# Key projection, gated key and key moved forward in the attention loop, from the fourth group on

## The chip, the cores and the metric

The kernel runs on one core of a Trainium2 chip. A core has five engines with instruction streams of their own: TensorE (matrix products, results into PSUM), VectorE, ScalarE (activations), GpSimd and SyncE (here: issuing transfers). They meet only at semaphores. The metric is the device time of one execution in microseconds, the median of several runs.

## The reference

The input x has 8 sequences of 1024 tokens with 128 numbers each. The output is x + attention(xn) + experts(xn), where xn is x normalised per token. Cut to what matters here:

```python
xn = layer_norm(xn, g, b)                       # attention half
q, k, v = split(xn @ qkv_w + qkv_b, 3)
k = k * sigmoid(xn @ gate_w + gate_b)
q = elu(q) + 1.0
k = elu(k) + 1.0
attn = einsum('btd,bsd->bts', q, k) * tril      # linear attention, no softmax
out = einsum('bts,bsd->btd', attn, v) / (sum(q * cumsum(k, 1)) + 1e-6)
# expert half: Sinkhorn gates over 8 experts, the two best, relu(x wg) * (x wp) @ wo
```

## The kernel before

The 8192 tokens are 64 tiles of 128. Attention works on groups of four tiles (512 tokens): NG = 16 groups, two per sequence. Within a sequence the keys and values of the tiles that are done are kept as a running state of 128 x 129 numbers, so that a tile needs scores only against itself (`scores`, masked), and the state for all earlier tiles. Even groups begin a sequence, so their first tile has no state to multiply with; odd groups end one, so their last tile adds none.

The kernel runs in three phases: normalisation and routing logits (to about 45 us), attention with the routing of tokens to pairs of experts worked in between (to 172 us), and two passes over the expert products (to the end).

For one group n of attention the engines do the following, in PSUM bank numbers of the code:

- TensorE: `project(n, "g")` (gate, L1521), `project(n, "k")` (key, L1529), `project(n, "q")` (query, L1535). From group 5 (SPLIT) on each projection is three products of rounded and remainder parts (L1517 to L1519), before that one plain product (L1516). `score(n)` (L1636) multiplies keys and queries tile by tile, `turn_key(n)` (L1644) turns the keys into token order, `add_state(n, c)` (L1572) adds tile c to the running state in bank 5, and `out_chunk(n, c)` (L1554 with the scores, L1557 with the state) gives the output of tile c.
- ScalarE: `tanh_gate` (L702, th), `save_kt` (L723, the turned keys into ktok), `round_z` (L741), `save_state(n, c)` (L733, the running state out of bank 5), `exp_query` (L708, eq), `exp_key` (L714, ek) and `relu_key` (L717, rk).
- VectorE: `finish(n)` (L999 to L1007, the division by the denominator and the sum into the row), `mask(n)` (L993), `gate_key(n)` (L969, kg, from th and the key projection), `query(n)` (L975, qp, from eq and the query projection), `key(n)` (L980, kp, from ek and rk), `divide_z` (L989), `divide_expert` (L1340), and small steps on one partition that build the tables of the expert passes, hung into the groups by `BEFORE_QUERY` and `BEFORE_KEY`.
- GpSimd scatters each finished tile's rows to the experts' order in memory (L592), when `row_done` says so; SyncE loads expert weights behind `o_ready`.

The order is written out by hand, engine by engine; nothing plans it. Every engine runs its instructions in the order written, so one that waits for a semaphore holds up all behind it. The loop of the change runs over n = EARLY = 3 to 15, and in its round n works on group n while it prepares group n + 1 (rounds 3 to 14). Waits that matter: `score(n)` waits for kp and qp of group n and for the mask of group n - 1, `add_state(n, 0)` for ktok, each `add_state` for the copy of the state before it, `out_chunk(n, 0)` for the mask, `gate_key` for th and the key projection, `exp_key` for kg. In the loop's round TensorE has this order (L1705 to L1727):

```python
project(n + 1, "g"); score(n); turn_key(n); project(n + 1, "k")
add_state(n, 0); project(n + 1, "q"); add_state(n, 1)
out_chunk(n, 0); out_chunk(n, 1); add_state(n, 2)
out_chunk(n, 2); add_state(n, 3); out_chunk(n, 3)
```

Of the kernel before, what the change touches and what calls it, by code (L numbers as in the profile page):

```python
# [22 lines left out]
def sparse_block_kernel(nc, x, qkv_w, qkv_b, gate_w, gate_b, ln_g, ln_b,  # L23
# [8 lines left out]
    NG = NT // G  # L32
# [56 lines left out]
    with ExitStack() as ctx:  # L89
# [254 lines left out]
        def z_high(n):  # L344
            return group(n % 2, z_split)
# [4 lines left out]
        def bank_q(n):  # L350
            return 1 if n <= EARLY else 2
# [268 lines left out]
        def _(act):  # L620
# [83 lines left out]
            def exp_query(n):  # L704
                act.wait_ge(q_ready, n + 1)
                if n > 0:
                    act.wait_ge(qp_done, n)
                act.activation(eq[:], psum[:, bank_q(n), :], ACT.Exp, bias=minus_one[:]).then_inc(eq_done, 1)  # L708

            def exp_key(n):  # L710
                act.wait_ge(kg_done, n + 1)
                if n > 0:
                    act.wait_ge(kp_done, n)
                act.activation(ek[:], kg[:], ACT.Exp)  # L714

            def relu_key(n):
                act.activation(rk[:], kg[:], ACT.Relu).then_inc(ek_done, 1)  # L717
# [69 lines left out]
            for n in range(EARLY, NG):  # L787
                ahead = n + 1 < NG
                if ahead:
                    tanh_gate(n + 1)  # L790
                save_kt(n)
                if not ahead:
                    act.wait_ge(route_dve, TABLES_STEP)
                    expert = pack_reader(mybir.EngineType.Activation)
                    first_expert = expert(0, 0)
                    act.wait_ge(w_divided, E - 1)
                if SPLIT <= n + 2 < NG:
                    round_z(n + 2)
                save_state(n, 0)
                if ahead:  # L800
                    exp_query(n + 1)
                else:
                    copy_first(0)
                save_state(n, 1)
                if ahead:
                    exp_key(n + 1)
                else:
                    copy_first(1)
                save_state(n, 2)
                if ahead:  # L810
                    relu_key(n + 1)
                save_state(n, 3)
                if n in SPLIT_AFTER:
                    round_expert(SPLIT_AFTER[n])
                if n == NG - 2:
                    round_expert(E - 2)
# [29 lines left out]
            for a in range(2):  # L846
# [5 lines left out]
                for i in range(-2, NE - 1):  # L852
                    n = n0 + i
# [15 lines left out]
        def _(dve):  # L869
# [94 lines left out]
            def gate_key(n):  # L964
                dve.wait_ge(th_done, n + 1)
                dve.wait_ge(k_ready, n + 1)
                if n > 0:
                    dve.wait_ge(ek_done, n)
                dve.scalar_tensor_tensor(kg[:], th[:], 1.0, psum[:, 1, :], ALU.add, ALU.mult).then_inc(kg_done, 1)  # L969

            def query(n):
                dve.wait_ge(eq_done, n + 1)
                if n >= 2:
                    dve.wait_ge(o_ready, n - 1)
                dve.scalar_tensor_tensor(qp[:, n % 2].rearrange("p g t -> p (g t)"), eq[:], 1.0, psum[:, bank_q(n), :],  # L975
                                         ALU.min, ALU.max).then_inc(qp_done, 1)

            def key(n):
                dve.wait_ge(ek_done, n + 1)
                dve.scalar_tensor_tensor(kp[:, n % 2].rearrange("p g t -> p (g t)"), ek[:], 1.0, rk[:],  # L980
                                         ALU.min, ALU.add).then_inc(kp_done, 1)
# [9 lines left out]
            def mask(n):  # L991
                dve.wait_ge(a_ready, n + 1)
                dve.tensor_tensor(scores[:, n % 2], psum[:, 4, :].rearrange("p (g t) -> p g t", g=G),  # L993
                                  causal[:].unsqueeze(1).to_broadcast([P, G, P]), ALU.mult).then_inc(a_masked, 1)
# [239 lines left out]
            def save_bounds():  # L1234
                dve.wait_ge(o_ready, EARLY + 1)
                dve.wait_ge(route_pe, PE_WIDE)
                link(dve.tensor_copy(bounds[:].rearrange("o w a k -> o (w a k)"), psum[0:1, 7, WIDE]))
# [113 lines left out]
            for n in range(EARLY, NG):  # L1351
                if n < NG - 1:
                    finish(n - 1)
                else:
                    finish_half(1)
                if n == EARLY + 1:
                    save_bounds()
                mask(n)
                if n == EARLY:
                    pair_bounds()  # L1360
                    divide_projections()
                if n + 1 < NG:
                    gate_key(n + 1)
                    if SPLIT <= n + 2 < NG:
                        divide_z(n + 2)
                    if n - 1 in SPLIT_AFTER:
                        divide_expert(SPLIT_AFTER[n - 1])
                    if n in BEFORE_QUERY:
                        BEFORE_QUERY[n]()
                    query(n + 1)  # L1370
                    if n in BEFORE_KEY:
                        BEFORE_KEY[n]()
                    key(n + 1)
            divide_expert(E - 2)
            for c in range(G):
                finish_last(c)
# [35 lines left out]
            for a in range(2):  # L1412
# [3 lines left out]
                for i in range(-2, NE - 1):  # L1416
                    n = n0 + i
# [11 lines left out]
        def _(pe):  # L1429
# [83 lines left out]
            def project(n, what):  # L1513
                def product(target, w):
                    if n < SPLIT:
                        return pe.matmul(target, w_in[:, w], group(n), start=True, stop=True)  # L1516
                    pe.matmul(target, w_high[:, w], z_high(n), start=True, stop=False)  # L1517
                    pe.matmul(target, w_low[:, w], z_high(n), start=False, stop=False)
                    return pe.matmul(target, w_high[:, w], z_low(n), start=False, stop=True)  # L1519

                if what == "g":  # L1521
                    if n == SPLIT:
                        pe.wait_ge(projections_divided, 1)
                    if n >= SPLIT:
                        pe.wait_ge(z_divided, n - SPLIT + 1)
                    if n > 0:
                        pe.wait_ge(th_done, n)
                    product(psum[:, 0, :], WG).then_inc(g_ready, 1)
                if what == "k":  # L1529
                    if n > EARLY + 1:  # L1530
                        pe.wait_ge(kg_done, n)
                    elif n > 0:
                        pe.wait_ge(qp_done, n)
                    product(psum[:, 1, :], WK).then_inc(k_ready, 1)
                if what == "q":  # L1535
                    if n <= EARLY:
                        pe.wait_ge(kg_done, n + 1)
                    elif n == EARLY + 1:
                        pe.wait_ge(route_dve, PLACED_STEP)
                    else:  # L1540
                        pe.wait_ge(qp_done, n)
                    product(psum[:, bank_q(n), :], WQ).then_inc(q_ready, 1)
# [85 lines left out]
            def score(n):  # L1628
                pe.wait_ge(kp_done, n + 1)
                pe.wait_ge(qp_done, n + 1)  # L1630
                if n == EARLY:
                    pe.wait_ge(route_dve, PLACED_STEP)
                if n > 0:
                    pe.wait_ge(a_masked, n)
                for c in range(G):
                    last = pe.matmul(psum[:, 4, c * P:(c + 1) * P], kp[:, n % 2, c, :], qp[:, n % 2, c, :],  # L1636
                                     start=True, stop=True)
                last.then_inc(a_ready, 1)
# [64 lines left out]
            for n in range(EARLY, NG):  # L1703
                ahead = n + 1 < NG
                if ahead:  # L1705
                    project(n + 1, "g")
                score(n)
                turn_key(n)
                if not ahead:
                    for c in range(G):  # L1710
                        add_state(n, c)
                        out_chunk(n, c)
                    turn_row(0)
                    turn_row(1)
                    continue
                project(n + 1, "k")
                add_state(n, 0)
                project(n + 1, "q")
                add_state(n, 1)
                out_chunk(n, 0)  # L1720
                out_chunk(n, 1)
                add_state(n, 2)
                if n == EARLY:
                    route_wide()
                out_chunk(n, 2)
                add_state(n, 3)
                out_chunk(n, 3)  # L1727
# [46 lines left out]
            for a in range(2):  # L1774
# [6 lines left out]
                for i in range(-2, NE - 1):  # L1781
                    n = n0 + i
# [29 lines left out]
```

## Time and profile before

| | us |
|---|---|
| median of 3 runs | 364.75 |
| lowest, highest | 364.55, 364.95 |
| span of the profiled execution | 365.3 |
| TensorE busy in it | 331.2 |
| VectorE busy | 268.4 |
| GpSimd busy | 268.1 |
| ScalarE busy | 236.1 |

The times of runs are those of executions on the chip; the span is that of one further execution, taken by the hardware profiler, from its first instruction to its last. The page gives no other time of that execution. Busy shares are averages over the three phases, which have different limits; the attention loop of the change lies between some 86 and 172 us of the span. In a timeline or a chain, each row starts with the time from the span's start and a length, both in us; x2 means two instructions merged. A plain float32 product shows as two passes, so one `add_state` is "x2" and the scores of a group are "x8". Matmuls are pipelined: their rows overlap in a timeline, while the chain shows the time by which each moves the end.

### The profile page before, as it was taken

The page shows a single profiled execution, that of the slowest core. Times are in us where ns is not written, and L with a number is a line of the kernel's source. Part 1 is how long each engine was busy: PE and PEld are TensorE (multiplying, and loading weights), DVE is VectorE, ACT ScalarE, POOL GpSimd, SP SyncE. Part 2 cuts the span into 40 slices and gives each one's busy share as a digit, 9 for nine tenths or more (in the row PEclk, how much of TensorE's full clock was granted, in tenths as well). Part 3 has the DMA queues.
Part 4 walks back from the last instruction along what each step waited for, and adds up shares of the span by engine and source line. Part 5 has one row for each costly group of instructions (what it writes and reads, how often), then busy time and mean ns, then how long its engine had stood idle before and what let it go on. Part 6 is the DMA issues. An engine that isn't in the chain of part 4 may idle for free.

```text
span 365.3 us, 8755 instructions
## 1 busy us (share of the span) xinstructions
PE 331.2 (91%) x2560; PEld 301.9 (83%) x2560; DVE 268.4 (73%) x726; ACT 236.1 (65%) x437; POOL 268.1 (73%) x364
## 2 busy tenths in 40 slices
PE   0788989879999999998999999999999999999980
PEld 0678748647888888876999999999899999999970
DVE  3898889998988888887576676567666667667640
ACT  2669854323767667566777775788677777777530
POOL 3496999975777776557577777777777777777773
PEclk9999999987999999999999999999999999999995
DMA  6999999999344342348599987617665565572110
GB/s 172 255 295 336 333 334 307 290 297 275 121 145 146 105 145 89 117 115 249 164 318 377 346 246 203 173 54 194 187 196 158 151 172 164 150 225 74 50 39 5
DMA packets 64189, 70.97 MB, mean 194 GB/s; under 512 B 6002, under 2 KB 59006, under 8 KB 64144
## 3 DMA queue, kind: packets, MB, share of 16 engines
q1 hardware_dynamic: 54016, 48.70, 49.0%
q0 software_dynamic: 8672, 21.19, 16.0%
q10 hardware_dynamic: 1456, 0.53, 0.7%
q8 instruction: 22, 0.36, 0.4%
q14 instruction: 23, 0.19, 0.2%
HBM read 28.54 MB, written 43.04 MB: 196 GB/s over the span
## 4 chain that ended last, share of the span: by engine, by line
PE 75%; DVE 12%; DMA 3%; issue 3%; POOL 2%; SPq 2%; ACT 2%; POOLq 0%; ACTq 0%; DVEq 0%
PE psum L1765 17%; PE psum L1750 8%; PE psum L1752 8%; PE psum L1751 8%; PE psum L1572 4%; PE psum L1654 4%; PE psum L1636 4%; DMA rows<-in_L_attn_x 3%; PE psum L1463 3%; PE psum L1516 2%; POOL out L614 2%; PE psum L1740 2%; PE psum L1554 2%; PE psum L1557 2%; PE psum L1519 2%
## 5 line engine op out<-in xcount | busy, mean ns | idle before, releaser
L592 POOL DMA_INDIRECT by_lower<-rows,slot_u x64 | 64.4, 1006 | 28.7 <-issue 18.4
L614 POOL DMA_INDIRECT out<-rows x70 | 68.9, 985 | 21.4 <-issue 16.5
L1750 PE MATMUL psum<-xT_high,w_now 128*128 128x256 f32 x256 | 77.1, 301 | 1.9 <-DVE xT_low L1387 1.1
L1765 PE MATMUL psum<-w_expert,hT 128*128 x560 | 75.4, 276 | 1.0 <-DVE hT L1396 0.7
L825 ACT ACTIVATE w_now<-w_split 128x1024 fp32r x63 | 66.7, 1059 | 14.7 <-PE psum L1752 14.7
L1751 PE MATMUL psum<-xT_low,w_now 128*128 128x256 f32 x256 | 71.6, 280 | 0.0
L1752 PE MATMUL psum<-xT_high,w_now 128*128 128x256 f32 x256 | 71.5, 279 | 0.0
L603 POOL DMA_INDIRECT by_upper<-rows x58 | 57.2, 987 | 17.7 <-issue 11.6
L1400 DVE TENSOR_TENSOR hT<-relu,psum 128x512 f32<-128x512 f32 x64 | 44.0, 688 | 35.5 <-ACT relu L844 18.0
L1765 PEld LDWEIGHTS psum<-w_expert,hT 128*128 128x128 f32 x560 | 68.7, 191 | 1.4 <-issue 1.3
L844 ACT ACTIVATE relu<-psum 128x512 f32<-128x512 f32 x64 | 38.2, 598 | 22.0 <-PE psum L1752 21.9
L1750 PEld LDWEIGHTS psum<-xT_high,w_now 128*128 128x128 f32 x256 | 48.2, 188 | 2.5 <-issue 2.5
L1751 PEld LDWEIGHTS psum<-xT_low,w_now 128*128 128x128 f32 x256 | 48.8, 191 | 0.0
L1752 PEld LDWEIGHTS psum<-xT_high,w_now 128*128 128x128 f32 x256 | 48.1, 188 | 0.0
L1408 DVE SCALAR_TENSOR_TENSOR rows<-psum,rows 128x128 f32<-128x128 f32 x128 | 39.5, 346 | 9.7 <-PE psum L1765 3.6
L555 POOL TENSOR_SCALAR rows<-rows,r1p,base_off 128x128 f32<-128x128 f32 x64 | 35.1, 564 | 0.1
L1387 DVE TENSOR_TENSOR xT_low<-psum,xT_high 128x256 fp32r<-128x256 f32 x64 | 27.1, 424 | 8.1 <-ACT xT_high L834 4.2
L1572 PEld LDWEIGHTS psum<-lv,ktok 128*128 128x128 f32 x112 | 17.9, 190 | 14.8 <-ACT ktok L723 7.7
L1572 PE MATMUL psum<-lv,ktok 128*128 128x129 f32 x112 | 26.0, 314 | 1.9 <-ACT state L733 0.9
L1654 PE MATMUL psum<-ident,rows 128*128 128x128 f32 x128 | 25.3, 273 | 0.0
L834 ACT ACTIVATE xT_high<-psum 128x256 fp32r<-128x256 f32 x64 | 23.5, 369 | 2.0 <-PE psum L1654 2.0
L1554 PE MATMUL psum<-lv,scores 128*128 128x129 f32 x128 | 24.5, 285 | 0.0
(277 smaller groups left out, 660.3 us busy)
## 6 DMA issues: line engine op xcount, KB each, us to landing
by_lower<-blank SPq DMA_DIRECT2D x1, 10140.0 KB, 34.4
by_upper<-blank SPq DMA_DIRECT2D x1, 10062.0 KB
rows<-by_upper SPq DMA_DIRECT2D x32, 258.0 KB, 3.0
rows<-by_lower SPq DMA_DIRECT2D x26, 260.0 KB, 4.3
rows<-in_L_attn_x SPq DMA_DIRECT2D x8, 512.0 KB, 9.8
lead_row<-by_lower SPq DMA_DIRECT2D x6, 260.0 KB
out<-rows POOLq DMA_INDIRECT x70, 2.5
w_expert<-in_L_ffn_wg SPq DMA_DIRECT2D x8, 128.0 KB, 2.5
```

Source lines behind the costliest of these rows:

```text
L592: pool.indirect_dma_start(by_lower, bass.IndirectOffsetOnAxis(ap=slot_u[:, t:t + 1], axis=0), rows[:, t, :], None)\
L603: pool.indirect_dma_start(by_upper, bass.IndirectOffsetOnAxis(ap=row(n)[:, k, SLOT_UP:SLOT_UP + 1].bitcast(U32), axis=0), row(n)[:, k, 0:R ...
L614: pool.indirect_dma_start(out_rows, bass.IndirectOffsetOnAxis(ap=row(n)[:, k, TOKEN:TOKEN + 1].bitcast(U32), axis=0), row(n)[:, k, BASE], ...
L825: act.activation(w_now[:, n % 2, :], w_split[:, bass.ds(number, 1), 0:4 * FF].rearrange("p a f -> p (a f)"), ACT.Copy).then_inc(w_copied, 1)
L1400: dve.tensor_tensor(hT[:, n % 3].rearrange("p f t -> p (f t)"), relu[:, n % 2], psum[:, 2 * (n % 2) + 1, :], ALU.mult).then_inc(h_done, 1)
L1408: dve.scalar_tensor_tensor(target, psum[:, 4 + n % 2, k * D:(k + 1) * D], row(n)[:, k, by:by + 1], target, ALU.mult, ALU.add)\
L1572: pe.matmul(psum[:, 5, 0:D1], ktok[:, c, :], lv[:, n * G + c, V1], start=(cb == 0), stop=True, skip_group_check=True).then_inc(s_ready, 1)
L1654: last = pe.transpose(turned_to(n)[:, k * P:(k + 1) * P], row(n)[:, k, Z], ident[:])
L1750: pe.matmul(target, high, x_high, start=True, stop=False)
L1751: pe.matmul(target, high, x_low, start=False, stop=False)
L1752: last = pe.matmul(target, low, x_high, start=False, stop=True)
L1765: last = pe.matmul(psum[:, 4 + n % 2, k * D:(k + 1) * D], hT[:, n % 3, f, k * P:(k + 1) * P], weights, start=(f == 0), stop=(f == FB - 1))
```

## The change

Three orders change, each in rounds 3 to 14 of the loop. On TensorE the key projection of group n + 1 comes straight behind its gate projection and ahead of `score(n)`, instead of behind `turn_key(n)`. On VectorE `gate_key(n + 1)` comes ahead of `mask(n)`, and `key(n + 1)` ahead of `query(n + 1)`; the small steps of `BEFORE_QUERY` now stand ahead of the key and those of `BEFORE_KEY` ahead of the query. On ScalarE `exp_key`, `relu_key` and `exp_query` take the places of `exp_query`, `exp_key` and `relu_key` between the copies of the state. All instructions and all waits stay the same.

```diff
--- before.py
+++ after.py
@@ -798,17 +798,17 @@
                     round_z(n + 2)
                 save_state(n, 0)
                 if ahead:
-                    exp_query(n + 1)
+                    exp_key(n + 1)
                 else:
                     copy_first(0)
                 save_state(n, 1)
                 if ahead:
-                    exp_key(n + 1)
+                    relu_key(n + 1)
                 else:
                     copy_first(1)
                 save_state(n, 2)
                 if ahead:
-                    relu_key(n + 1)
+                    exp_query(n + 1)
                 save_state(n, 3)
                 if n in SPLIT_AFTER:
                     round_expert(SPLIT_AFTER[n])
@@ -1355,22 +1355,23 @@
                     finish_half(1)
                 if n == EARLY + 1:
                     save_bounds()
+                if n + 1 < NG:
+                    gate_key(n + 1)
                 mask(n)
                 if n == EARLY:
                     pair_bounds()
                     divide_projections()
                 if n + 1 < NG:
-                    gate_key(n + 1)
                     if SPLIT <= n + 2 < NG:
                         divide_z(n + 2)
                     if n - 1 in SPLIT_AFTER:
                         divide_expert(SPLIT_AFTER[n - 1])
                     if n in BEFORE_QUERY:
                         BEFORE_QUERY[n]()
-                    query(n + 1)
+                    key(n + 1)
                     if n in BEFORE_KEY:
                         BEFORE_KEY[n]()
-                    key(n + 1)
+                    query(n + 1)
             divide_expert(E - 2)
             for c in range(G):
                 finish_last(c)
@@ -1704,6 +1705,7 @@
                 ahead = n + 1 < NG
                 if ahead:
                     project(n + 1, "g")
+                    project(n + 1, "k")
                 score(n)
                 turn_key(n)
                 if not ahead:
@@ -1713,7 +1715,6 @@
                     turn_row(0)
                     turn_row(1)
                     continue
-                project(n + 1, "k")
                 add_state(n, 0)
                 project(n + 1, "q")
                 add_state(n, 1)
```

## Rows read from the trace of the kernel before

**Rows 1.** The page's first part: busy time, share of the span, number of instructions.

```profile
PE 331.2 (91%) x2560; PEld 301.9 (83%) x2560; DVE 268.4 (73%) x726; ACT 236.1 (65%) x437; POOL 268.1 (73%) x364
```

**Rows 2.** Who waited for whom, 86 to 168 us: total us, times, longest.

```profile
ACT ktok L723 <- PE psum L1644: 10.9, 12, 1.4
...
PEld psum L1572 <- ACT ktok L723: 5.3, 12, 0.7
...
PEld psum L1636 <- DVE kp L980: 4.2, 8, 0.8
```

**Rows 3.** Chain of waits inside the attention loop, 100 to 128 us: start, us, what.

```profile
115.03 0.44 PE psum L1644 x4
...
116.17 0.47 PE psum L1572 x2
...
117.35 0.22 PE psum L1572 x2
...
118.47 0.33 PE psum L1572 x2
...
119.72 0.70 DVE kp L980
...
120.47 1.16 PE psum L1636 x8
...
124.89 0.49 PE psum L1572 x2
```

**Rows 4.** Timeline of TensorE, last two groups: start, us, instruction, idle before and releaser.

```profile
161.47 0.60 PE L1644 MATMUL psum<-ident,kp 128*128 128x128 f32 x4
...
167.00 1.16 PE L1636 MATMUL psum<-qp,kp 128*128 128x128 f32 x8 [0.31 <-DVE kp L980]
167.99 0.60 PE L1644 MATMUL psum<-ident,kp 128*128 128x128 f32 x4
169.28 0.49 PE L1572 MATMUL psum<-lv,ktok 128*128 128x129 f32 x2 [0.69 <-ACT ktok L723]
```

**Rows 5.** Chain of waits of the whole run, around groups 3 and 4.

```profile
87.42 0.89 PE psum L1636 x8
88.75 0.86 PE psum L1516 x2
89.92 0.86 PE psum L1516 x2
94.14 1.00 PE psum L1636 x8
```

**Rows 6.** Timeline of ScalarE, groups 7 and 8.

```profile
118.13 0.63 ACT L714 ACTIVATE ek<-kg 128x512 f32<-128x512 f32 x1
118.82 0.28 ACT L733 ACTIVATE state<-psum 128x129 f32<-128x129 f32 x1
119.00 0.62 ACT L717 ACTIVATE rk<-kg 128x512 f32<-128x512 f32 x1
...
123.28 0.28 ACT L733 ACTIVATE state<-psum 128x129 f32<-128x129 f32 x1
123.99 0.69 ACT L708 ACTIVATE eq<-psum,minus_one 128x512 f32<-128x512 f32 x1 [0.43 <-PE psum L1519]
```

**Rows 7.** Timeline of VectorE, groups 13 and 14.

```profile
158.51 0.18 DVE L1324 CAST row_tile<-rA 1x76 int32<-1x76 f32 x1
...
159.73 0.69 DVE L980 SCALAR_TENSOR_TENSOR kp<-ek,rk 128x512 f32<-128x512 f32 x1
...
164.71 0.69 DVE L975 SCALAR_TENSOR_TENSOR qp<-eq,psum 128x512 f32<-128x512 f32 x1 [0.55 <-ACT eq L708]
...
166.25 0.69 DVE L980 SCALAR_TENSOR_TENSOR kp<-ek,rk 128x512 f32<-128x512 f32 x1
```

**Rows 8.** Two stretches: width, busy us by engine, granted TensorE clock, DMA share, GB/s.

```profile
83.00:87.40 4.40, 4.40 (x19) 3.64 (x19) 4.19 (x10) 0.28 (x1) 1.20 (x4) 0.56 1.14 260
167.00:170.00 3.00, 2.31 (x18) 2.08 (x18) 2.08 (x6) 0.82 (x3) 2.39 (x3) 1.00 0.86 241
```

## The prediction

> **What bounds the kernel now.** I read the page's busy shares first: TensorE leads at 91% [rows 1]. Then I listed who waits for whom inside the stretch in which the attention loop runs (86 to 168 us). TensorE's weight loads stand still there for two things that come back in all or most groups: the keys in token order (ktok, 12 waits, 5.3 us) and the finished key kp at the scores (8 waits, 4.2 us) [rows 2]. Then I followed one group in the chain of waits [rows 3]. The reader is to see that TensorE's own work is nearly the whole of a group and that a few short waits are the rest. Behind the loop TensorE's expert matmuls and then GpSimd's output stores make up the chain; all of them are released by what the loop finishes, so I take a shift of the loop's end to pass through one to one.
>
> Let t(n) be the moment when TensorE has finished turning the keys of group n. Before the change t(3) is 88.75 (the next matmul starts there) and t(4) is 94.14 + 1.00 + 0.44 = 95.58 [rows 3, 5]; t(14) is 161.47 + 0.60 = 162.07 and t(15) 167.99 + 0.60 = 168.59 [rows 4]. So the ten groups between t(4) and t(14) take 6.65 us each, and the last 6.52.
>
> **What the change moves on TensorE.** Nothing is added or removed; each of 12 groups keeps its instructions, and no DMA changes its place in a queue. The key projection of group n+1 leaves its place between turn_key(n) and add_state(n, 0) and goes ahead of score(n).
>
> In its old place it filled a wait. The turn ends at 115.03 + 0.44 = 115.47, the projection runs to 116.17, and add_state starts right there [rows 3]: the copy of the turned keys on ScalarE was ready just then. What TensorE does without that filling stands in the same trace: group 15 has no projection, and there the turn ends at 168.59 and add_state starts at 169.28 after 0.69 us of idling for ktok, and takes 0.49 [rows 4]. The same first add_state takes 0.47 in group 7 [rows 3], so its slow start is paid in both orders. The projection's 0.70 us was therefore free, and afterwards it is paid in front of the scores, while the 0.69 us stays as an idle gap. TensorE runs its matmuls in order: behind the waiting add_state(n, 0) are the query projection, the other states and all outputs of the group.
>
> **What it takes away.** Two waits. First, score(n) waited for the key: kp starts at 119.72 and the scores at 120.47 take 1.16 us [rows 3], against 0.89 where nothing was late [rows 5]. With 0.70 us of projection in front, the query, which is now the last to come, has that much more time. Second, exp_query stood between the first two state copies on ScalarE, and in even groups add_state 2 waited for the second copy (it starts late, at 124.89, with 0.27 us more than the 0.22 of an undisturbed one [rows 3]). Now exp_key stands there, whose input is ready long before.
>
> **One group afterwards**, from t(n), all from [rows 3, 4] with the score's 0.89 from [rows 5]: wait 0.69, add_state 0.49, query projection 0.71 (from 116.17 + 0.47 to 117.35), add_state 0.22, two outputs 0.90 (from 117.35 + 0.22 to 118.47), add_state 0.22, two outputs 0.90, gate and key projection 1.41, scores 0.89, turn 0.44: 6.87 us. An even group has one output matmul fewer and one state more, at the same price. That is a floor as long as the copy of ktok takes what it takes, and it is 0.22 over the 6.65 of before.
>
> Is something late on top? With t(8) = 120.47 + 1.16 + 0.44 = 122.07 [rows 3], ScalarE starts state copy 0 at 123.28 - 122.07 = 1.21 behind t; the next activation starts 0.18 after a state copy, and a state copy 0.69 after an activation (118.13 to 118.82 to 119.00 [rows 6]). So exp_key starts at 1.39, copy 1 at 2.15 (behind its add_state), relu_key at 2.33 (done by 2.95), copy 2 at 3.04, exp_query at 3.22, done at 3.91 (0.69 [rows 6]). Add_state 2 comes at 2.77 and finds copy 1 done (2.15 + 0.28 = 2.43). Add_state 3, in even groups only, comes at 3.43 and finds copy 2 at 3.32, only 0.11 earlier; where the data comes late such a load costs 0.27 more [rows 3]. I cannot see how much of that shows: bounds 0 and 0.27 in five groups. I take 0.13, the middle, because the margin lies between the two cases. VectorE: key at 3.0 to 3.7, query at 3.95 to 4.65; the scores come at 4.14 + 1.41 = 5.55. So the query has 0.9 us to spare. The gate product, which waits for th and the key projection, now stands ahead of the mask, with the split of z and the key queued behind; TensorE's first output waits for the mask. That output comes 0.69 + 0.49 + 0.71 + 0.22 = 2.11 after t, and the mask, even behind a gate product that starts only with the scores' end at t - 0.44, ends by 0.94. I cost this move at nothing; the cover is 1.2 us, and a delay beyond it would count in full.
>
> **The two ends of the loop.** Group 3: the projection of group 4 is still the plain one, 0.86 us [rows 5], and score(3) did not wait before, so t(3) moves by +0.86. From t(3) to t(4): wait 0.69, add_state 0.49, query projection 0.86, then what TensorE did from 89.92 + 0.86 = 90.78 to the gate projection at 94.14 - 0.71 = 93.43 (2.65, less 0.1, my guess at what a late second copy costs there as in even groups), gate and key 1.41, scores and turn 1.33: 7.33 against 6.83, so +0.50. Group 14: before, the half finish stood between query and key and the key at 166.25 released score(15) [rows 7]. Query, finish half and key keep their lengths, but the query is last, behind exp_query: key 3.0 to 3.69, finish half to 4.54 (166.25 - 164.71 = 1.54, less 0.69 for the query), query to 5.23, scores 5.28 plus 1.60 with the turn: 6.88 against 6.52, so +0.36. If only exp_query set it, -0.25.
>
> **The sum.** 0.86 + 0.50 + 10 x 0.22 + 5 x 0.13 + 0.36 = 4.57; I take off 0.3 because 1.41 for two projections and 0.90 for two outputs are roundings upward of 0.70 and 0.89: +4.3. The profiled execution has a span of 365.3, 0.55 above the median of 364.75; the differences are added to the median: 364.75 + 4.3 = 369.05, forecast 369.0. Ends: low 0.86 + 0.4 + 1.9 - 0.25 = +2.9; high 0.86 + 0.6 + 2.2 + 5 x 0.27 + 0.36 + 0.3 = +5.7. Its own range is 367.6 to 370.5.
>
> **Rivals.**
> Faster: the wait for ktok is not paid in full. The period is 6.18 plus the wait, and it equals 6.65 at a wait of 0.47; below that the change gains. If the copy were as hidden as now, the ten groups would gain 4.7 and, with +1.4 at the start and nothing at the end, the time would be 361.4. For it speaks that the score's wait goes (4.2 us in the loop [rows 2]); against it the 0.69 of group 15 [rows 4] and that ScalarE idled for the turn 12 times [rows 2], so the copy already starts at once and cannot come sooner. 0.09.
> No change: the wait comes out near 0.47 and the ends cancel: 364.7. 0.07.
> Slower still: VectorE or ScalarE makes the scores or states late again. The longest tables between key and query take 1.22 (158.51 to 159.73 [rows 7]): key to 3.69, tables to 4.91, query to 5.60 against 5.55, no slack at all. If the even groups keep their whole state wait and a few groups get a late score (0.3 each), +2 more: 371.0. 0.14.
> The clock: the granted clock was 0.56 at 83.0 to 87.4, between the 1.2 and 2.4 GHz levels, where TensorE had just come out of thin routing work, but 1.00 at 167 to 170 with group 15's gap in it [rows 8]. If short gaps in every group dropped it to 0.56 in half of the groups, 6.18 x 0.8 x 6 = 30 more, some 399. 0.02. The Trainium skill, "TensorE: Matmul & The Clock Gate", section "A second HAM failure mode: psum-queue depth-cycling", has TensorE's clock oscillate between both levels when it idles briefly between groups of matmuls every iteration. That would make of this change the 399 of the clock rival; the trace, with 1.00 through such a gap, so far does not bear it out.
>
> **How the numbers follow.** Forecast 0.68, slower still 0.14, clock 0.02, no change 0.07, faster 0.09. About 0.2% (0.7 us) is what a measurement of this kernel tells from no change. Slower 0.84, same 0.07, faster 0.09. The range 366.4 to 371.3 takes in the forecast's own and most of the slower rival.
>
> **What would show it.** In the profile after: an idle time of about 0.69 us before the first add_state of each of 12 groups, released by ktok, in total some 8 us where [rows 2] have 5.3; no wait of the scores for kp; t(4) to t(14) near 69 us instead of 66.5. It is wrong if the period is 6.65 or less, if the scores still wait for the query, or if the granted clock falls in the loop.

## The result, and the profile after

Four executions of the changed kernel took 369.6 us in the median, four of the kernel before on the same chip 364.85; the ratio is 1.0115 (95% interval 1.0082 to 1.0147), so the change costs some 4.2 us (3.0 to 5.4) where 4.3 was forecast. A second measurement, beside the experiments below, gave 1.0127 (1.0080 to 1.0174).

Single executions of the kernel before differ by up to some 6 us, and the slowest of them show the lowest mean granted clock (0.969 and 0.970). In some of the profiled ones the granted clock falls ahead of the loop: from 78 to 86 us it is 0.63 in the one of before ([rows 8] have 0.56 in a part of it) and 1.00 in the one after, so their spans, 365.3 and 367.3, are not compared with each other. What I compare below is a piece of the loop in which the granted clock is 1.00 in both: t(4) to t(14), the ten groups of the prediction.

The first part of the page after, to compare with [rows 1]:

```profile
PE 325.0 (88%) x2560; PEld 300.9 (82%) x2560; DVE 267.4 (73%) x726; ACT 236.2 (64%) x437; POOL 268.5 (73%) x364
```

TensorE's busy time fell by 6 us, while the span grew. In part that is the clock, since the lower one before the loop made products longer (a plain projection took 1.32 us there, against 0.86 in [rows 5]). The ten groups alone, t(4) to t(14), have no such difference (columns as in [rows 8]):

```profile
94.30:163.89 69.59, 62.56 (x430) 55.19 (x430) 56.64 (x160) 45.66 (x100) 46.81 (x47) 1.00 0.36 118
```

TensorE is idle for 69.59 - 62.56 = 7.03 us of them. The waits of the loop after (86 to 173 us, columns as in [rows 2]) say on what:

```profile
ACT ktok L723 <- PE psum L1645: 21.1, 13, 2.9
...
PEld psum L1573 <- ACT ktok L723: 12.0, 13, 0.9
PE psum L1573 <- ACT ktok L723: 8.9, 13, 0.7
...
PEld psum L1637 <- issue: 1.7, 2, 1.1
```

The key no longer holds the scores: what were 8 waits, 4.2 us, of the scores' weight loads for kp has gone from the list, and 2 waits put down to "issue" are left. The wait for ktok has grown from 5.3 to 12.0 us on the weight loads, and TensorE's matmuls themselves, which in [rows 2] have no such row, now idle 13 times for ktok, 8.9 us in all; ten times 0.69, and 0.16 at one of the scores, are the idle time of the ten groups. (The prediction set its "some 8 us" beside the 5.3 of the weight loads; what answers to it is the 8.9 of the matmuls.) The chain of waits of the whole run has the copy on it now, which it passed by in [rows 3]:

```profile
113.82 0.89 PE psum L1637 x8
115.19 0.60 ACT ktok L723
115.84 0.49 PE psum L1573 x2
120.66 0.89 PE psum L1637 x8
```

In each group the chain goes from the scores and the turn to ScalarE's ktok and back. One group in TensorE's timeline (columns as in [rows 4]):

```profile
111.49 0.49 PE L1573 MATMUL psum<-lv,ktok 128*128 128x129 f32 x2
...
114.55 0.60 PE L1645 MATMUL psum<-ident,kp 128*128 128x128 f32 x4
115.84 0.49 PE L1573 MATMUL psum<-lv,ktok 128*128 128x129 f32 x2 [0.69 <-ACT ktok L723]
...
117.97 0.39 PE L1573 MATMUL psum<-lv,ktok 128*128 128x129 f32 x2
```

The turn ends at 115.15 and add_state 0 starts at 115.84 after 0.69 us: the same gap as in group 15 of [rows 4], where there had never been a projection to fill it. The first row, 111.49, is the fourth add_state of the even group before it: 0.49 us long instead of the 0.39 of the last row, behind a state copy on ScalarE (timeline; the last fence is the same add_state in the chain of waits from 100 to 128 us):

```profile
110.44 0.62 ACT L717 ACTIVATE rk<-kg 128x512 f32<-128x512 f32 x1
111.16 0.28 ACT L733 ACTIVATE state<-psum 128x129 f32<-128x129 f32 x1
```

```profile
111.57 0.41 PE psum L1573 x2
```

Copy 2 starts at 111.16, when relu_key is through, and is done at 111.44, 0.05 before the row of the add_state. In the chain that add_state moves the end by 0.41 us instead of 0.22.

The turn's rows of groups 3 and 4, and those of 14 and 15 with the scores ahead of them, give t(n) after; they answer to [rows 4, 5]. A group's time is from its t to the next one, so an even group begins with the turn of an even n:

```profile
86.39 0.60 PE L1645 MATMUL psum<-ident,kp 128*128 128x128 f32 x4
...
93.70 0.60 PE L1645 MATMUL psum<-ident,kp 128*128 128x128 f32 x4
```

```profile
162.33 1.13 PE L1637 MATMUL psum<-qp,kp 128*128 128x128 f32 x8 [0.16 <-issue]
163.29 0.60 PE L1645 MATMUL psum<-ident,kp 128*128 128x128 f32 x4
...
169.16 1.13 PE L1637 MATMUL psum<-qp,kp 128*128 128x128 f32 x8 [0.97 <-issue]
170.13 0.60 PE L1645 MATMUL psum<-ident,kp 128*128 128x128 f32 x4
```

| | before | predicted | after |
|---|---|---|---|
| t(3) to t(4) | 6.83 | 7.33 | 94.30 - 86.99 = 7.31 |
| odd group, without 13 | 6.59 to 6.60 | 6.84 to 6.87 | 6.81 to 6.83 |
| even group | 6.63 to 6.66 | 0.13 more than odd | 7.01 to 7.03 |
| group 13 | 6.88 | as the odd ones | 7.22 |
| t(4) to t(14) | 66.5 | 69.05 | 163.89 - 94.30 = 69.59 |
| t(14) to t(15) | 6.52 | 6.88 | 170.73 - 163.89 = 6.84 |

Both scores with a wait put down to "issue" waited for the query. For score(14), VectorE's timeline shows it behind the longest tables:

```profile
159.71 0.69 DVE L980 SCALAR_TENSOR_TENSOR kp<-ek,rk 128x512 f32<-128x512 f32 x1 [0.93 <-ACT rk L717]
160.33 0.30 DVE L1324 CAST row_tile<-rA 1x76 int32<-1x76 f32 x1
...
161.54 0.69 DVE L975 SCALAR_TENSOR_TENSOR qp<-eq,psum 128x512 f32<-128x512 f32 x1
```

The tables start at 160.33, the query ends at 162.23, the scores start at 162.33; group 13 took 7.22 us. It was the longest of the ten before the change too, with 6.88 us. Score(15) starts at 169.16, 0.1 us behind a query that stands behind the half finish.

### The profile page after: what moved, and what is told of

Read it like the earlier page. It is cut to its first block, busy times and chain, and to the rows that moved or that the text cites. A ratio compares the mean times of both kernels' runs of the same rounds, so it can differ in the third digit from the quotient of the medians.

```text
span 367.3 us, 8750 instructions
## 1 busy us (share of the span) xinstructions
PE 325.0 (88%) x2560; PEld 300.9 (82%) x2560; DVE 267.4 (73%) x726; ACT 236.2 (64%) x437; POOL 268.5 (73%) x364
## 4 chain that ended last, share of the span: by engine, by line
PE 74%; DVE 15%; ACT 2%; issue 2%; POOL 2%; DMA 2%; POOLq 0%; SPq 0%; DVEq 0%
PE psum L1766 17%; PE psum L1751 8%; PE psum L1752 8%; PE psum L1753 8%; PE psum L1573 4%; PE psum L1655 4%; PE psum L1637 3%; PE psum L1555 3%; PE psum L1558 3%; PE psum L1464 3%; DVE stats L910 3%; ACT ktok L723 2%; POOL out L614 2%; PE psum L1741 2%; PE psum L1518 2%
## 5 line engine op out<-in xcount | busy, mean ns | idle before, releaser
L592 POOL DMA_INDIRECT by_lower<-rows,slot_u x64 | 65.4, 1021 | 30.5 <-issue 18.1
L1573 PE MATMUL psum<-lv,ktok 128*128 128x129 f32 x112 | 24.5, 301 | 9.9 <-ACT ktok L723 8.9
L723 ACT ACTIVATE ktok<-psum 128x512 f32<-128x512 f32 x16 | 9.5, 597 | 24.8 <-PE psum L1645 24.8
L733 ACT ACTIVATE state<-psum 128x129 f32<-128x129 f32 x56 | 15.6, 279 | 15.0 <-PE psum L1573 12.3
```

Source lines behind the costliest of these rows:

```text
L592: pool.indirect_dma_start(by_lower, bass.IndirectOffsetOnAxis(ap=slot_u[:, t:t + 1], axis=0), rows[:, t, :], None)\
L1573: pe.matmul(psum[:, 5, 0:D1], ktok[:, c, :], lv[:, n * G + c, V1], start=(cb == 0), stop=True, skip_group_check=True).then_inc(s_ready, 1)
```

## The experiments

Theory A: the loss is TensorE idling for ktok, since nothing fills the wait any more. Theory B: TensorE's order is harmless and the new orders on VectorE or ScalarE cost. Each of the eight kernels was timed beside the kernel before on the same chip, four on one chip and four on another. TensorE's groups, from the ends of the turns in each trace. Group 13, with the longest tables, is in the second column, but four rows of the third leave it out (6.88 before, 7.23 changed, 7.05 with two copies, 7.74 with the longer gap):

| kernel | t(4) to t(14) | odd, even group | ratio to before (95%) |
|---|---|---|---|
| before | 66.5 | 6.60 to 6.66, both | 1 |
| changed, again | 69.66 | 6.83, 7.02 | 1.0127 (1.0080 to 1.0174) |
| TensorE's order only | 71.24 | 6.92, 7.33 | 1.0143 (1.0096 to 1.0190) |
| TensorE's order undone | 69.60 | 6.77 to 7.25, both | 1.0132 (1.0079 to 1.0185) |
| ... and mask first | 67.57 | 6.53 to 7.27, both | 1.0102 (1.0060 to 1.0145) |
| ... and tables behind the query | 64.33 | 6.49 to 6.51, 6.32 to 6.47 | 0.9985 (0.9948 to 1.0021) |
| ... and old orders in rounds 3, 14 | 64.34 | 6.49 to 6.51, 6.32 to 6.47 | 0.9966 (0.9937 to 0.9994) |
| changed, ktok in two copies | 67.71 | 6.62, 6.83 | 1.0056 (1.0023 to 1.0090) |
| changed, longer gap | 74.82 | 7.36, 7.53 | 1.0292 (1.0244 to 1.0340) |

**TensorE's order only.** The kernel before with this:

```diff
                 if ahead:
                     project(n + 1, "g")
+                    project(n + 1, "k")
                 score(n)
...
-                project(n + 1, "k")
                 add_state(n, 0)
```

> Only TensorE's order of the change (key projection ahead of the scores); VectorE and ScalarE keep their old orders. Theory A (the loss is TensorE idling 0.69 us for ktok, no longer filled): the gap stands in each of 12 groups, and exp_query still stands between the first two state copies, so even groups keep their state waits on top: odd groups 6.85 to 6.95 us, even groups 7.2 to 7.45, some 371 us in all, 1.5 to 2 above the changed kernel. Theory B (the new orders on VectorE and ScalarE cost, TensorE's order is harmless): about 364.8, as before.

TensorE's timeline of an even group, the first, third and fourth add_state:

```profile
108.64 0.49 PE L1572 MATMUL psum<-lv,ktok 128*128 128x129 f32 x2 [0.69 <-ACT ktok L723]
...
110.78 0.49 PE L1572 MATMUL psum<-lv,ktok 128*128 128x129 f32 x2
...
111.63 0.49 PE L1572 MATMUL psum<-lv,ktok 128*128 128x129 f32 x2
```

The gap of 0.69 us is there, and both later add_states take 0.49, behind state copies that come late: ScalarE starts exp_query at 109.87 and only then the copy for the third add_state, which ends at 110.73. 71.24 us for ten groups, odd 6.92 and even 7.33, is what A gave. B falls: TensorE's order alone makes the loss, and the new orders on the other two engines together take 0.3 us of it back in even groups (7.33 to 7.02) and 0.1 in odd ones. In the total this kernel is not told from the changed one.

**TensorE's order undone.** The reverse edit on the changed kernel.

> The change with TensorE's order put back; VectorE and ScalarE keep the new orders. Theory A: no idling for ktok before the first add_state. The scores then come 0.7 us sooner and the query, behind key and small tables on VectorE, is late for them by about the tables' length less 0.4 us: groups of 6.6 to 6.85 us, 364 to 366.5 in all. Theory B: the loss stays, 369 to 370, and the waits are on VectorE's results.

I missed this: ten groups took 69.60, not 66 to 68.5, and the total did not fall. TensorE and then VectorE in an even group (timelines):

```profile
111.47 0.38 PE L1573 MATMUL psum<-lv,ktok 128*128 128x129 f32 x2
112.27 0.71 PE L1555 MATMUL psum<-lv,scores 128*128 128x129 f32 x4 [0.41 <-DVE scores L993]
...
115.33 1.13 PE L1637 MATMUL psum<-qp,kp 128*128 128x128 f32 x8
```

```profile
110.92 0.69 DVE L969 SCALAR_TENSOR_TENSOR kg<-th,psum 128x512 f32<-128x512 f32 x1 [1.39 <-issue]
111.53 0.68 DVE L993 TENSOR_TENSOR scores<-psum,causal 128x512 f32<-128x512 f32 x1
...
113.28 0.69 DVE L980 SCALAR_TENSOR_TENSOR kp<-ek,rk 128x512 f32<-128x512 f32 x1
113.89 0.61 DVE L1269 TENSOR_TENSOR rB<-placed,len_s 1x456 f32<-1x456 f32 x1
114.54 0.69 DVE L975 SCALAR_TENSOR_TENSOR qp<-eq,psum 128x512 f32<-128x512 f32 x1
```

The gap at ktok is gone, but another has come: the first output, at 112.27, idles 0.41 us for the mask. The mask (111.53) stands behind the gated key (110.92), and that waits for the key projection, which is late again. This is the longest of these waits: the gated key starts 0.46 us behind the end of the projection here, for a reason that the trace does not name, and 0.1 us behind it in most groups. Over the loop the weight loads of the first output wait 12 times for the mask, 3.4 us in all. Then the tables (113.89) hold up the query (114.54 to 115.23) until the scores, at 115.33, which start slowly (1.13 us). So this run by itself speaks neither for A nor for B: the new orders on VectorE and ScalarE need TensorE's part, and cost as much without it.

**Mask first.** The same kernel with the mask ahead of the gated key:

```diff
-                if n + 1 < NG:
-                    gate_key(n + 1)
                 mask(n)
...
                 if n + 1 < NG:
+                    gate_key(n + 1)
```

> The change with TensorE's order put back and the mask again ahead of the gated key; key ahead of query with the tables between stays. Theory A' (with the key projection late, the gated key ahead of the mask held the mask and so TensorE's first output): that wait of 0.4 us in even and some 0.1 in odd groups goes, the scores' wait for the query behind the tables stays: ten groups in 67 to 68.3 us instead of 69.6. Rival (the late query alone makes the loss): 69 or more, as with the gated key first.

TensorE's timeline of an even group, then VectorE's ahead of its first row:

```profile
107.71 1.13 PE L1636 MATMUL psum<-qp,kp 128*128 128x128 f32 x8 [0.28 <-issue]
...
110.98 0.38 PE L1572 MATMUL psum<-lv,ktok 128*128 128x129 f32 x2
111.20 0.61 PE L1554 MATMUL psum<-lv,scores 128*128 128x129 f32 x4
```

```profile
106.27 0.61 DVE L1259 TENSOR_TENSOR placed<-bounds,pair_at 1x456 f32<-1x456 f32 x1
106.92 0.69 DVE L975 SCALAR_TENSOR_TENSOR qp<-eq,psum 128x512 f32<-128x512 f32 x1
```

The first output, at 111.20, follows the second add_state without a wait; the scores (107.71) still wait for the query, which ends at 107.61 behind the table step: 0.28 us of idle time and a slow start. Ten groups in 67.57, within 67 to 68.3: of the 3.1 us over the kernel before, 2.0 came with the gated key ahead of the mask. The 1.1 that are left, and 2.2 more, go when the tables make way for the query, as the next kernel shows.

**Tables behind the query.** On top of that:

```diff
                     key(n + 1)
-                    if n in BEFORE_KEY:
-                        BEFORE_KEY[n]()
                     query(n + 1)
+                    if n in BEFORE_KEY:
+                        BEFORE_KEY[n]()
```

> TensorE's old order, ScalarE's new one, and on VectorE mask, gated key, key, query and only then the small tables that stood between key and query. Theory A: neither ktok nor the query holds TensorE: odd groups about 6.16 us, even ones about 6.35 (one late state copy), against 6.65 before; with the late query of group 14 some 360 to 361.5, faster than both kernels. Theory B: ScalarE's new order still costs, 366 or more.

TensorE's timeline, the first, third and fourth add_state of an even group and the scores that follow the odd one; then ScalarE's exp_query and VectorE's query ahead of these scores:

```profile
107.60 0.49 PE L1572 MATMUL psum<-lv,ktok 128*128 128x129 f32 x2
...
109.53 0.45 PE L1572 MATMUL psum<-lv,ktok 128*128 128x129 f32 x2
...
110.35 0.49 PE L1572 MATMUL psum<-lv,ktok 128*128 128x129 f32 x2
...
118.23 1.13 PE L1636 MATMUL psum<-qp,kp 128*128 128x128 f32 x8
```

```profile
116.73 0.68 ACT L708 ACTIVATE eq<-psum,minus_one 128x512 f32<-128x512 f32 x1
```

```profile
117.44 0.69 DVE L975 SCALAR_TENSOR_TENSOR qp<-eq,psum 128x512 f32<-128x512 f32 x1 [0.48 <-PE psum L1557]
```

No matmul idles for ktok or the mask; the state copies are still just late, and the query in odd groups ends at 118.13, 0.1 before the scores, which start slowly (1.13 us). Ten groups took 64.33, 2.2 below the kernel before and 5.3 below the changed one, so B falls here too: ScalarE's new order is in it. I had put the odd groups at 6.16; by the query's 0.1 and the slow start of 0.24 they take 6.5. ScalarE's new order has a part in that: exp_query stands last in it and ends at 117.41, and the query starts at 117.44. The total that I expected, 360 to 361.5, did not come: this kernel is not told from before. The execution profiled had a lower clock in round 3 (t(3) to t(4) took 8.23), and t(14) to t(15) took 6.85; why the totals of the other executions do not follow the loop stays open.

**Old orders in rounds 3 and 14.**

```diff
+                    if EARLY < n < NG - 2:
                         key(n + 1)
                         query(n + 1)
                         ...
+                    else:
+                        query(n + 1)
+                        ...
+                        key(n + 1)
```

and on ScalarE likewise.

> The version of mask, gated key, key, query, tables with TensorE's old order, but rounds 3 and 14 of the loop keep the old orders of VectorE and ScalarE too. Theory A (TensorE is the limit; what counts is that neither ktok nor a late query or mask holds it): t(3) to t(4) back at about 6.8 us, ten groups in 64.3 as there (66.5 before), t(14) to t(15) 6.5 instead of 6.85; the loop 2.2 shorter than before, some 362.6. Theory B (ScalarE's new order costs): the loop no shorter than before.

The turns of groups 4, 14 and 15:

```profile
92.47 0.60 PE L1652 MATMUL psum<-ident,kp 128*128 128x128 f32 x4
```

```profile
156.81 0.60 PE L1652 MATMUL psum<-ident,kp 128*128 128x128 f32 x4
...
163.35 0.60 PE L1652 MATMUL psum<-ident,kp 128*128 128x128 f32 x4
```

Ten groups in 64.34, the last in 6.54, t(3) to t(4) in 6.77: 2.2 below before in the loop, and 0.9966 (0.9937 to 0.9994) in the whole, some 1.2 us. So this version is faster than both kernels, by less than the 2.2 us that its loop gains. In the profiled execution a part is lost behind the loop: from t(15) to the end it takes 198.1 us, the kernel before 196.7. Of TensorE's waits from 163 us to the end, the kernel before does not have this one:

```profile
PE psum L1662 <- DMA rows<-by_lower: 1.5, 1, 1.5
```

By the profile TensorE, which comes sooner to the expert passes, stands there until a transfer of rows has landed.

**Ktok in two copies.** The changed kernel with

```diff
-                act.activation(ktok[:], psum[:, 3, :] ..., ACT.Copy).then_inc(kt_saved, 1)
+                for h in range(2):
+                    ...
+                    act.activation(ktok[:, 2 * h:2 * h + 2, :],
+                                   psum[:, 3, 2 * h * P:(2 * h + 2) * P] ..., ACT.Copy).then_inc(kt_saved, 1)
```

and add_state 0 waiting for the first, add_state 2 for the second. ScalarE's rounding of z also moves ahead of the first copy, without a wait for the turn.

> The changed kernel, with the copy of the turned keys cut into two copies of two tiles each (the first add_state waits for the first alone), and ScalarE's rounding of z moved ahead of it, into ScalarE's idle time. Theory A: the idle time before the first add_state falls from 0.69 to about 0.42 us in 13 groups and the period by as much: 6.59 odd, 6.75 even, about 366.4 in all. Theory B: the wait is not what costs, so 369 to 370 as changed.

The turn and the first add_state:

```profile
112.97 0.60 PE L1647 MATMUL psum<-ident,kp 128*128 128x128 f32 x4
114.04 0.49 PE L1575 MATMUL psum<-lv,ktok 128*128 128x129 f32 x2 [0.47 <-ACT ktok L724]
```

The wait is 0.47 us instead of 0.69, and odd groups went from 6.83 to 6.62, even ones from 7.02 to 6.83. The wait of 0.47 is by chance the point at which the prediction's faster rival decides, and the odd group is where that said: 6.62 against 6.60 before. What stays above the kernel before is the even groups' late copy (0.49 for the fourth add_state here too), group 13 and the two ends.

**Longer gap.** The changed kernel, with ScalarE's rounding of z put ahead of the copy but behind the end of the turn, in rounds 3 to 13:

```diff
+                if SPLIT <= n + 2 < NG:
+                    act.wait_ge(kt_ready, n + 1)
+                    round_z(n + 2)
                 save_kt(n)
...
-                if SPLIT <= n + 2 < NG:
-                    round_z(n + 2)
                 save_state(n, 0)
```

> The changed kernel with ScalarE's rounding of z (0.6 us) put between the end of the turn and the copy of the turned keys, in rounds 3 to 13: the same instructions, a longer wait for ktok. Theory A (each 0.1 us of that wait is 0.1 us of the period): idle before the first add_state about 1.25 us instead of 0.69, odd groups about 7.4, even ones 7.55, ten groups in 75 us, some 375 in all. Theory B (the wait has slack elsewhere): ten groups at 69.6 as in the changed kernel.

```profile
113.10 0.49 PE L1574 MATMUL psum<-lv,ktok 128*128 128x129 f32 x2 [1.21 <-ACT ktok L723]
...
120.63 0.49 PE L1574 MATMUL psum<-lv,ktok 128*128 128x129 f32 x2 [1.21 <-ACT ktok L723]
```

The wait is 1.21 us, 0.52 more, with the same instructions; odd groups take 7.36 (0.53 more), even ones 7.53 (0.51 more). From 0.47 over 0.69 to 1.21 us the period follows the wait one to one. That is the claim of theory A, shown in both directions. The granted clock from t(4) to t(14) is 1.00 here as well.

**The changed kernel again.**

> The changed kernel once more, on the chip of the three others, to have its span of the loop beside theirs: ten groups in 69.6 us, 1.0 to 1.5% above the kernel before. Theory A and B expect the same here.

69.66 us for ten groups, 1.0127: the same loop in the second set of runs, so the figures of both sets can be set beside each other.

## Why the prediction was right

Point by point:

- *The projection filled the wait for ktok, and the wait stays when it goes.* Shown: 0.69 us in the 13 groups from 3 to 15, no matmul idle for it in the loop before outside group 15, and the period follows the wait one to one in two further kernels.
- *One group afterwards, 6.87 less the roundings.* Measured 6.83 in odd groups. All terms held; each stood as a row in the trace before.
- *Late state copy in even groups, 0.13 between 0 and 0.27.* Measured 0.19 to 0.2, so the five even groups cost 0.3 us more than I took. Both moments came as forecast: in the group shown above, with t(6) = 108.13, add_state 3 stands in the chain at 111.57, 3.44 behind t, where I had 3.43, and the end of copy 2 at 3.31, where I had 3.32. The margin was no margin, because 3.43 is the chain's time. The row of an undisturbed add_state is 0.39 us long and moves the end by 0.22, so it begins some 0.17 sooner, at 3.27, and the copy ends after that.
- *The ends, +0.50 and +0.36.* Measured 7.31 - 6.83 = +0.48 and 6.84 - 6.52 = +0.32. From t(15) to the end of the span it is 196.7 us before and 196.6 after, so the loop's shift did pass through one to one.
- *+0.86 ahead of score(3), which "did not wait before".* This term is paid only at the lower clock. The rows of score(3) after, and in the version with the old orders in rounds 3 and 14, which has TensorE's old order (granted clock from 78 to 86 us 1.00 in both):

```profile
85.39 1.16 PE L1637 MATMUL psum<-qp,kp 128*128 128x128 f32 x8 [1.03 <-DVE kp L980]
```

```profile
84.70 1.16 PE L1644 MATMUL psum<-qp,kp 128*128 128x128 f32 x8 [1.89 <-DVE kp L982]
```

Score(3) waits for VectorE's key there with either order, 1.89 us without the key projection in front and 1.03 with it: the 0.86 is covered in full. From the routing's product with `member` to t(3) both take 10.72 us. Where the clock was 0.61 in that stretch, it is 11.72 with TensorE's order undone and 12.60 in the changed kernel again, so there it is paid. The profile of before (0.63) was one of those.
- *The sum.* The parts after are 0.48 + 3.09 + 0.32 = 3.89 without the 0.86 and 4.75 with it; the measured 4.2 (3.0 to 5.4) does not tell them apart. For the ten groups I had 69.05 - 66.5 = 2.55, and they took 3.09. That the sum of 4.3 lies so near is in part luck: a term that a full clock does not pay stands against 0.54 that the ten groups lack.
- *Query has 0.9 us to spare, costs nothing.* True but for the longest tables: in group 13 the query was late and the group took 7.22, 0.4 over the other odd ones (before it was 6.88, 0.28 over them). That is the rival "slower still", in one group; the prediction named the place and left it out of the sum. So one of its signs of being wrong, scores that wait for the query, did show in two groups: in group 14, where the sum had it, and in 13.
- *The gate product ahead of the mask costs nothing.* True in the changed kernel, and only there: with the key projection late it cost 2.0 us in ten groups (69.60 against 67.57). The prediction gave the cover, 1.2 us, without saying that it hangs on the projection's new place.
- *Faster rival.* Fell by the 0.69; with the wait at 0.47 its break-even was met in odd groups (6.62 against 6.65), while even ones stayed 0.18 above by the late copy.
- *Clock rival.* Fell: short gaps of 0.69 us in every group left the granted clock at 1.00 from t(4) to t(14). The oscillation that the Trainium skill tells of ("TensorE: Matmul & The Clock Gate", section "A second HAM failure mode: psum-queue depth-cycling") did not come here, nor at gaps of 1.21 us.
- *The base.* I set the span of 365.3 beside the median of 364.75 and took it for 0.55 more. The runs after show the span 1.7 us below the run's own time (367.3 and 369.03), so that execution of before was slower than the median by some 2 us. As only differences were added to the median, the base did no harm; the 0.86, though, was read from that execution's slow stretch.

## What to carry to other kernels

Before moving work forward on an in-order engine, look at what it stood between: if it ran just as long as another engine needed, it was free there, and it costs its full length elsewhere unless a wait there covers it, as it did at score(3). A group in the same trace that lacks the work (here the last one) often shows the naked wait. And orders on several engines belong together: each half of this change alone (TensorE's order; VectorE's and ScalarE's) gave a loop as slow as the whole or slower, while ScalarE's new order with TensorE's old one, the key ahead of the query and the tables behind it took 2.2 us off the loop before. And a term read from a stretch at a lower clock holds for that clock: the same stretch at 1.00 had a wait that covered it.

## What was not expected of the hardware

An operand that arrives just before its use costs more than its delay: add_states whose copy ended 0.05 us ahead have rows of 0.49 us instead of 0.39, and in the chain they move the end by 0.41 instead of 0.22. Scores behind a query that ended 0.1 us ahead have rows of 1.13 instead of 1.05 and move the end by 1.13 instead of 0.89, since the undisturbed row begins 0.16 us inside the product before it. The idle time in front of them is close to nothing in some groups and adds to this in others (0.16 us at score(14)).
